# A shifted-window transformer block on eight cores: the opening order written out by hand, without matmuls of zeros

### What is the reference?

```python
x = jnp.transpose(x, (0, 2, 3, 1)); shortcut = x
xs = jnp.roll(_ln(x, norm1_g, norm1_b), (-SHIFT, -SHIFT), axis=(1, 2))
xw = xs.reshape(B, H // WS, WS, W // WS, WS, C).transpose(0, 1, 3, 2, 4, 5).reshape(-1, N, C)
qkv = (xw @ qkv_w.T + qkv_b).reshape(-1, N, 3, HEADS, HD)
...
attn = jnp.einsum('bnhd,bmhd->bhnm', q * SCALE, k) + rpb[None]
attn = attn.reshape(B, nW, HEADS, N, N) + mask[None, :, None]
attn = jax.nn.softmax(attn.reshape(-1, HEADS, N, N), axis=-1)
out = jnp.einsum('bhnm,bmhd->bnhd', attn, v).reshape(-1, N, C) @ proj_w.T + proj_b
...
x = shortcut + out
h = jax.nn.gelu(_ln(x, norm2_g, norm2_b) @ fc1_w.T + fc1_b, approximate=False)
x = x + h @ fc2_w.T + fc2_b
```

### Which lines change?

The set-up work becomes steps of its own, twelve kinds (`ONCE`), which `plan()` leaves out. The start of each engine's list is replaced by a list written by hand (`OPENING`): 116 entries for TensorE, 111 for ScalarE, 177 for DVE and 82 for POOL; what `plan()` had in it and the hand has not follows behind in the plan's order. PSUM banks stay as planned. `OPENING_WARM` sets the seven numbers of zeros to 0; the 26 and 8 at the start stay. Weight splitting is cut finer: queries and keys apart from values, fc1 apart from the projection, fc2 in two halves, with semaphores of their own. Of the six groups of bias matmuls of the first norm two stay behind the transposes, four go behind `values`, ahead of `queries_keys_45` 0. Of each mask table one copy is loaded instead of three, and the additions write the other two from it.

```diff
+    "qkv_biases_out": ("dve", 2, 370, 0),
+    "qkv_weights_hi": ("act", 4, 600, 0), "qkv_weights_lo": ("dve", 4, 660, 0),
+    "sum_tables": ("pool", 1, 3500, 0), "sum_late_tables": ("pool", 1, 3500, 0),
+    "fc1_biases_out": ("dve", 1, 370, 0),
+    "fc1_weights_hi": ("act", 2, 880, 0), "fc1_weights_lo": ("dve", 2, 960, 0),
+    "proj_weights_hi": ("act", 1, 550, 0), "proj_weights_lo": ("dve", 1, 600, 0),
+    "fc2_weights_hi": ("act", 2, 670, 0), "fc2_weights_lo": ("dve", 2, 740, 0),
...
+
+ONCE = ("qkv_biases_out", "qkv_weights_hi", "qkv_weights_lo", "sum_tables", "sum_late_tables",
+        "fc1_biases_out", "fc1_weights_hi", "fc1_weights_lo", "proj_weights_hi", "proj_weights_lo",
+        "fc2_weights_hi", "fc2_weights_lo")
...
         left -= 1
     return order, bank, before, max(ends.values()), ends, warm
 
+OPENING = {
+    "pe": [
...
+OPENING_WARM = {("s", 2, 0): 0, ("s", 0, 1): 0, ("pt", 0, 0): 0, ("pt", 4, 0): 0, ("pj", 0, 0): 0,
+    ("o", 0, 1): 0, ("pt", 4, 1): 0}
+
+
+def opened_by_hand(order, warm):
+
+
+    for engine, first in OPENING.items():
+        order[engine] = first + [step for step in order[engine] if step not in first]
+    warm.update(OPENING_WARM)
...
             sp.dma_start(rpb_sb[:, :], rpb).then_inc(bias_table_in, 16)
-            for p in range(PH):
-                sp.dma_start(score_bias[:, 0, p, :], mask[:, 0]).then_inc(bias_table_in, 16)
...
-            for p in range(PH):
-                sp.dma_start(score_bias[:, 1, p, :], mask[:, 1]).then_inc(late_table_in, 16)
...
-            def biases(dst, col, count, beta):
-
-                for n in range(count):
+            def biases(dst, col, groups, beta, full):
+
+                for n in groups:
...
-                last.then_inc(bias_full, 1)
...
-                    biases(bank(*BIAS_TILE)[:, T:], OQ, BF1, BETA1)
-                    pe.wait_ge(qkv_ready, 1)
...
+                if t == 0:
+                    pe.wait_ge(qkv_ready, 2)
+                if t == 0 and i == 0:
+                    wait_bank("ql", 1, 0)
+                    biases(bank("ql", 1, 0)[:, T:], OQ, range(2, BF1), BETA1, qkv_bias_full)
+                if t == 0 and i == 1:
+                    pe.wait_ge(qkv_bias_ready, 2)
...
+                if t == 0:
+                    pe.wait_ge(qkv_ready, 4)
...
+            def qkv_weights_hi(t, i):
+
+                cols, part = qkv_part(i), i % 2
+                if i == 0:
+                    act.wait_ge(gain_ready, 1)
+                    act.wait_ge(qkv_in, 32)
+                act.activation((wa_hi, wb_hi)[part][:, cols], (stage_a, stage_b)[part][:, cols], ID,
+                               scale=gain[:, part:part + 1]).then_inc(qkv_hi, 1)
...
+            def fc1_weights_hi(t, part):
                 act.wait_ge(gain_ready, 1)
-                act.wait_ge(qkv_in, 32)
-                for part, (hi, stage) in enumerate(((wa_hi, stage_a), (wb_hi, stage_b))):
-                    act.activation(hi[:, 0:OF1], stage[:, 0:OF1], ID, scale=gain[:, part:part + 1]
-                                   ).then_inc(qkv_hi, 1)
...
                     part, i = xtok[0][:, g, C * par:C * par + C], 2 * g + par
                     act.activation(part, part, ID, bias=shift1[0:TG, i:i + 1],
                                    scale=rstd1[0:TG, i:i + 1]).then_inc(norm1, 1)
-                if g == NPAIR - 1:
-                    qkv_weights_hi()
...
+                if t == 0:
+                    act.wait_ge(qkv_bias_ready, 1)
...
-            def fc1_weights_lo():
-                for part, (hi, lo, stage) in enumerate(((wa_hi, wa_lo, stage_a),
-                                                        (wb_hi, wb_lo, stage_b))):
-                    dve.wait_ge(fc1_hi, 2 * part + 2)
-                    weights_lo(hi, lo, stage, slice(OF1, OPJ), gain[:, 2 + part:3 + part])
-                    last = weights_lo(hi, lo, stage, slice(OPJ, NWT), W_SCALE)
-                last.then_inc(fc1_ready, 1)
...
+            def fc1_weights_lo(t, part):
+                dve.wait_ge(fc1_hi, part + 1)
+                weights_lo(*halves[part], slice(OF1, OPJ), gain[:, 2 + part:3 + part]
+                           ).then_inc(fc1_ready, 1)
...
+            def qkv_weights_lo(t, i):
+                dve.wait_ge(qkv_hi, i + 1)
+                weights_lo(*halves[i % 2], qkv_part(i), gain[:, i % 2:i % 2 + 1]
+                           ).then_inc(qkv_ready, 1)
+
+            def qkv_biases_out(t, i):
+                dve.wait_ge(qkv_bias_full, i + 1)
+                lo, hi = ((0, 2), (2, BF1))[i]
+                biased_by(bank(*(BIAS_TILE, ("ql", 1, 0))[i])[:, T + lo:], lo, hi, QKV_SCALE,
...
                                       ALU.mult, ALU.add).then_inc(norm1, 1)
-                if g == NPAIR // 2 - 1:
-                    qkv_weights_lo()
...
-                if t == 0 and i == 2:
-
-                    dve.wait_ge(bias_full, 1)
-                    biased_by(bank(*BIAS_TILE)[:, T:], 0, BF1, QKV_SCALE)
...
                 dve.tensor_reduce(row_max[:, n, :], windows(logits[:, n % PH, :]), AX.X, ALU.max
                                   ).then_inc(s_max, 1)
-                if t == 0 and n == 1:
-
-                    fc1_weights_lo()
...
+            def sum_tables(t, i):
+                pool.wait_ge(bias_table_in, 32)
+                softmax_biases(0, bias_table)
+
+            def sum_late_tables(t, i):
+                pool.wait_ge(bias_table_in, 32)
+                pool.wait_ge(late_table_in, 16)
+                softmax_biases(1, late_table)
+
+            def softmax_biases(kind, done):
+
+                for p in reversed(range(PH)):
+                    last = pool.tensor_tensor(windows(score_bias[:, kind, p, :]),
+                                              windows(score_bias[:, kind, 0, :]),
+                                              rpb_sb[:, N * p:N * p + N].unsqueeze(1)
                                               .to_broadcast([128, NW, N]), ALU.add)
-                last.then_inc(bias_table, 1)
+                last.then_inc(done, 1)
 
...
-                    softmax_biases(0)
                     return
...
                                        ALU.mult, ALU.add).then_inc(norm1, 1)
-                if t == 2 and g == NPAIR - 1:
-                    softmax_biases(1)
```

More of the change, by code:

```diff
@@ L152 @@
     "attended_lo": lambda s, i: [("attended_hi", i, s)],
-    "project": lambda s, i: [("attended_lo", 1, s), ("shortcut", i, s)],
+    "project": lambda s, i: [("attended_lo", 1, s), ("shortcut", i, s)]
+                            + [("proj_weights_lo", 0, 0)] * (s == 0),
     "shortcut": lambda s, i: [("contracted", 2, s - X_TILES)],
@@ L257, in ready @@
         for need in needs:
-            if not 0 <= need[2] < PAIRS:
+            if need[0] in ONCE or not 0 <= need[2] < PAIRS:
                 continue
@@ L473, in swin_block @@
         order, BANK, BEFORE, _, _, WARM = plan()
+        opened_by_hand(order, WARM)
         BIAS_TILE = next(tile for tile in BANK
@@ L614, in biases @@
                                             start=False, stop=True)
-                last.then_inc(bias_full, 1)
+                last.then_inc(full, 1)
             def warm_up(count):
@@ L717, in scores @@
                         pe.wait_ge(late_in, 32)
-                        biases(bank("s", first, t)[:, T:], OF1, HT, BETA2)
+                        biases(bank("s", first, t)[:, T:], OF1, range(HT), BETA2, fc1_bias_full)
                     if i == 2:
@@ L788, in hidden @@
                     wait_bank("f", n, m)
+                if m == 0 and i == 0:
+                    pe.wait_ge(fc1_ready, 2)
                 if i == 0:
@@ L1035, in fc2_weights_lo @@
-            def fc2_weights_lo():
-                dve.wait_ge(fc2_hi, 1)
-                weights_lo(w2_hi, w2_lo, stage_2, slice(0, HT * C), W_SCALE).then_inc(fc2_ready, 1)
-            def qkv_weights_lo():
-                for part, (hi, lo, stage) in enumerate(((wa_hi, wa_lo, stage_a),
-                                                        (wb_hi, wb_lo, stage_b))):
-                    dve.wait_ge(qkv_hi, part + 1)
-                    last = weights_lo(hi, lo, stage, slice(0, OF1), gain[:, part:part + 1])
-                last.then_inc(qkv_ready, 1)
@@ L1046, in biased_by, with proj_weights_lo @@
-            def biased_by(src, lo, hi, scale):
+            halves = ((wa_hi, wa_lo, stage_a), (wb_hi, wb_lo, stage_b))
+            def fc1_weights_lo(t, part):
+                dve.wait_ge(fc1_hi, part + 1)
+                weights_lo(*halves[part], slice(OF1, OPJ), gain[:, 2 + part:3 + part]
+                           ).then_inc(fc1_ready, 1)
+            def proj_weights_lo(t, i):
+                dve.wait_ge(proj_hi, 2)
+                for part in range(2):
+                    last = weights_lo(*halves[part], slice(OPJ, NWT), W_SCALE)
+                last.then_inc(proj_ready, 1)
```

253 lines of the change are left out of this document (203 added, 50 removed), and 23 rows, old and new, of the table OPENING.

### What did one profiled run look like?

The page is one execution under the profiler, slowest core; times in us unless marked ns, Lnnn a source line. Parts: engine busy times, 40 slices in busy tenths (PEclk is TensorE's granted clock), DMA queues, the critical chain, the costliest instruction groups (busy, mean ns, idle before and its releaser), DMA issues.

```text
span 413.9 us, 14281 instructions; the slowest of 8 cores (408.1 to 413.9 us)
## 1 busy us (share of the span) xinstructions
PE 381.6 (92%) x5572; PEld 256.6 (62%) x5572; DVE 286.6 (69%) x813; ACT 272.9 (66%) x580; POOL 275.7 (67%) x346
## 2 busy tenths in 40 slices
PE   5693978878899999989999999999999999999996
PEld 2572645756556765676668666766686657665553
DVE  4572577799775799678948994898289918846601
ACT  1531513545788768885888689768977796587490
POOL 6439059346649965997499849984984399457491
PEclk9686859898999999999999999999999999999999
DMA  7960200001000211020301130003000300010001
GB/s 181 310 220 2 58 3 3 3 2 46 15 2 3 61 60 60 3 57 6 118 3 24 41 118 2 6 2 120 0 4 4 118 2 4 2 60 2 28 32 60
DMA packets 5682, 19.09 MB, mean 46 GB/s; under 512 B 766, under 2 KB 2174, under 8 KB 5616
## 3 DMA queue, kind: packets, MB, share of 16 engines
q1 hardware_dynamic: 4544, 13.85, 10.2%
q10 hardware_dynamic: 1072, 4.32, 3.6%
HBM read 13.35 MB, written 4.82 MB: 44 GB/s over the span
## 4 chain that ended last, share of the span: by engine, by line
PE 77%; DVE 5%; POOL 5%; DMA 4%; issue 4%; SPq 2%; ACT 2%; ACTq 0%; DVEq 0%; POOLq 0%
PE ps L594 26%; PE ps L813 18%; PE ps L590 6%; PE ps L703 5%; PE ps L602 4%; DMA xs<-in_x_win 4%; PE ps L757 4%; PE ps L643 4%; PE ps L738 4%; PE ps L489 4%; POOL h_lo L1357 2%; PE ps L632 1%; POOL xs L1349 1%; POOL xtok L1328 1%; PE ps L633 1%
## 5 line engine op out<-in xcount | busy, mean ns | idle before, releaser
L1357 POOL TENSOR_TENSOR h_lo<-gelu,h_hi 128x392 f16<-128x392 f32 x96 | 88.5, 929 | 21.8 <-ACT h_hi L969 20.3
L1373 POOL TENSOR_TENSOR probs<-expd,row_inv 128x392 f32<-128x392 f32 x48 | 39.3, 844 | 43.1 <-DVE row_inv L1235 43.1
L969 ACT ACTIVATE gelu<-ps,bias 128x392 f32<-128x392 f32 x96 | 59.3, 618 | 4.2 <-PE ps L594 4.1
L1349 POOL TENSOR_TENSOR xs<-xs,vec 128x784 f32<-128x784 f32 (+1 forms) x32 | 36.6, 1167 | 37.5 <-DMA xs<-in_x_win 37.5
L969 ACT ACTIVATE h_hi<-ps,bias 128x392 f16<-128x392 f32 x96 | 59.7, 622 | 0.0
L813 PE MATMUL ps<-h_hi,w_hi 128*128 128x392 f16 (+1 forms) x192 | 48.2, 335 | 1.1 <-issue 0.8
L813 PE MATMUL ps<-h_lo,w_hi 128*128 128x392 f16 (+1 forms) x192 | 47.5, 329 | 1.1 <-issue 1.1
L813 PE MATMUL ps<-h_hi,w_lo 128*128 128x392 f16 (+1 forms) x192 | 47.5, 329 | 0.0
L1364 POOL TENSOR_TENSOR logits<-logits,row_max 128x392 f32<-128x392 f32 x48 | 39.5, 843 | 7.4 <-DVE row_max L1222 7.3
L1080 DVE BATCH_NORM_STATS2 stats<-ps 98x6 f32<-98x192 f32 x64 | 18.6, 350 | 32.7 <-PE ps L633 32.6
L1298 POOL TENSOR_TENSOR rstd<-var,power_sb 98x4 f32<-98x4 f32 (+1 forms) x25 | 29.8, 1192 | 12.5 <-DVE less L1091 12.5
(11 more groups left out here) (148 smaller groups left out, 1049.1 us busy)
## 6 DMA issues: line engine op xcount, KB each, us to landing
xs<-in_x_win SPq DMA_DIRECT2D x8, 588.0 KB, 4.5
out_dram<-xs SPq DMA_DIRECT2D x7, 588.0 KB, 3.0
xtok<-in_x_tok ACTq DMA_DIRECT2D x6, 588.0 KB
score_bias<-in_mask SPq DMA_DIRECT2D x6, 196.0 KB, 13.1
xtok<-in_x_tok SPq DMA_DIRECT2D x1, 588.0 KB
out_dram<-xs SPq DMA_DIRECT2D x3, 196.0 KB, 1.9
stage<-in_w_fc SPq DMA_DIRECT2D x1, 576.0 KB, 17.6
stage_a<-in_w_a SPq DMA_DIRECT2D x1, 480.0 KB, 11.5
```

Source lines behind the costliest of these rows:

```text
L969: act.activation(tile, bank("f", i, m)[:, 0:T], ACT.Gelu, bias=bias[:, BF1 + j:BF1 + j + 1], scale=1.0 / W_SCALE).then_inc(done, 1)
L1349: return pool.tensor_tensor(x1, x1, vec[:, col:col + 1].unsqueeze(2).to_broadcast(list(x1.shape)), ALU.add)
L1357: pool.tensor_tensor(h_lo[par][:, j, :], gelu[:, i % HT, :], h_hi[par][:, j, :], ALU.subtract).then_inc(low_done, 1)
L1373: pool.tensor_tensor(probs[:, par, p].rearrange("p g b n -> p (g b) n")[:, :, 0:N], expd[:, n % PH, :].rearrange("p (w n) -> p w n", n=N), ...
```

### How fast was the old version?

| | |
|---|---|
| median of two runs (415.09 and 467.2) | 441.15 us |
| the profiled execution | 415.74 us |
| its span on core 7, the slowest | 413.9 us |
| TensorE busy | 381.6 us, 92% |
| POOL, DVE, ScalarE busy | 275.7, 286.6, 272.9 us |
| mean granted TensorE clock, core 7 | 0.955 |

### What was predicted before the run?

TensorE is full from 114.83 us on, so time is won only ahead of it, where it waits for POOL and DVE. 23.2 us won less 3.8 given back is 19.4 net: 415.7 to 396 us, range 388 to 406.

### Faster or slower?

Faster: a run takes 4.6% less time than it did.

The changed kernel takes 396.23 us (median of 11 executions), the kernel before 415.18 (of 10): a ratio of 0.954, 95% interval 0.951 to 0.957. The forecast was 396.0. That the total came out so close is partly luck, since misses of both signs cancel: one step of the sum missed by 4 us, another term had its cost mainly from another cause, and the stretches from `scores` 0 of pair 1 on gave more than I took. The profiled execution took 397.79 us.

A forecast was written before the change was run, and what follows sets the result against it.

The forecast's parts named there:

- To the transposes: Up to pair 1's transposes (39.83 us before): POOL normalises pair 1 earlier, ending TensorE's wait; -6.9 us, bounds -8.4 and -3.8.
- the transfer rival: At the start, DVE's pair 1 statistics wait for their tokens and delay the first `queries_keys`: +3.1 us, 399, chance 0.08.
- To `scores` 2: From pair 1's transposes to `scores` 2 of pair 0: zeros and wait go, DVE's weights come earlier; -7.7 us, bound -5.
- To `hidden`: Stretches to `scores` 0 of pair 1, `project` and `hidden` of pair 0: -3.1, -2.5 and -3.0 us, DVE setting the floor.
- The DVE rival: Zeros only filled waits for DVE, so the stretches from 57.54 us on give nothing: +8.6 us, 405, chance 0.07.
- +2.0 for the zeros that are gone: Cost on TensorE: the 82 zeros no longer hold the clock; +2.0 us, bounds 0 and +14.5.
- Both clock rivals: Clock falls before `project` and `hidden` (411, chance 0.08), or stays low all the way to `hidden` (425, chance 0.04).
- The costs behind 114.83: After `hidden` of pair 0 starts, three `normalise_1` steps of pair 3 stand between POOL's `hidden_lo` steps: +1.0 us.
- 0.8 us at `sum_tables`: Cost in the opening: POOL's table additions run beside DVE's weight parts and share one read interface; +0.8 us.
- the forecast wrong above all: A new wait behind 130 us, since all of the gain rests on the later stretches keeping their length.
- landmarks named as signs: TensorE's predicted start times from pair 1's transposes (31 to 35 us) to `hidden` of pair 0 (92 to 99 us).
- The rival "slower": Clock stays low to `hidden`, which starts at 124.4 us; over 2% slower from three quarters at half clock; 425, chance 0.04.

The follow-up runs named there:

- e7: Changed kernel with DVE's `normed_lo_1` 1 and 2 of pair 0 ahead of the statistics of pair 1: 393.77 us, ratio 0.951.
- e3: Kernel before with only POOL's six `shortcut` steps of pairs 0 to 2 moved behind the norm of pair 1: 412.11 us, ratio 0.993.
- e9: Kernel before with POOL's six `shortcut` steps behind the norm of pair 1 and the fc1 and projection weights split earlier: 411.91 us, ratio 0.992.
- e12: Kernel before with fc1 and projection weights split earlier and POOL's six `shortcut` steps behind `subtract_max` 1 of pair 0: 405.88 us, ratio 0.976.
- e1: Kernel before without its seven planned rows of zeros, order untouched: 419.85 us, ratio 1.011.
- e5: Changed kernel with DVE's second half of the fc2 weights ahead of `projected` 0 of pair 1: 394.36 us, ratio 0.951.
- e2: Changed kernel with the seven planned rows of zeros put back: 403.27 us, ratio 0.972.

### Why was the prediction right, and where it was not?

**To the transposes: the step failed.** "I take TensorE's 32.96 as it was" was wrong: TensorE came 4.24 us later, and -6.9 became -2.6, outside the bound of -3.8. Four groups of biases moved behind `values` cost 2.41 us there (30.64 to 33.05). I wrote that none is saved, and let them be paid by an earlier start of 2.5 us. Of that 0.6 came (21.36 for 21.96). Before, the six groups and the work behind them stood so:

```profile
18.12 0.28 PE L610 MATMUL ps<-vec,stage_a 128*128 128x1 f32 x2
...
21.96 0.51 PE L594 MATMUL ps<-xna_hi,wa_hi 128*128 128x392 f16 x1
...
26.73 0.24 PE L590 MATMUL ps<-wa_hi,xna_hi 128*128 128x192 f16 x1
...
30.12 0.21 PE L703 MATMUL ps<-k_hi,q_full 32*49 32x49 f16 x4
```

In the changed kernel the biases begin 0.65 us later (18.77 for 18.12), and the two groups that are left take some 1.9 us where two took 1.2 before, at the lower clock. Then TensorE waits 0.63 us for DVE:

```profile
14.67 1.52 DVE L1239 SCALAR_TENSOR_TENSOR wa_lo<-stage_a,gain,wa_hi 128x512 f16<-128x512 f32 x1 [2.62 <-ACT wa_hi L1057]
16.11 0.74 DVE L1239 SCALAR_TENSOR_TENSOR wb_lo<-stage_b,gain,wb_hi 128x512 f16<-128x512 f32 x1
...
18.48 1.66 DVE L1294 BATCH_NORM_STATS2 stats<-xtok 98x6 f32<-98x192 f32 x6
20.17 1.04 DVE L1390 TENSOR_TENSOR xna_lo<-ps,xna_hi 128x392 f16<-128x392 f32 x2
```

The statistics (1.66 us, named in the step and not charged) stand ahead of `xna_lo`, but on this core only that last wait is theirs; e7, which moves them, starts `queries_keys` 1.1 us earlier on the median core. The remaining 2.4 us are longer stretches of the same work: `queries_keys` takes 5.98 us for 4.77, and from 33.05 to the transposes 4.15 for 2.84, at lower clock. Why the clock is lower there is open; no zeros were taken out in this step. The statistics had no wait for their transfer at 18.48: the transfer rival falls.

**To `scores` 2: right, -7.7 of -7.7**, and in the main for the reason given: DVE had `k_lo` ready (e3, e9 and e12 show the weights as the thread that held it). Two smaller misses cancel in it: the transposes took 1.06 us instead of 1.99, now at full clock, and the biases 4.64 instead of 3.69, as the clock fell among them. What I added, that taking out the zeros alone would give nothing here, held in e1; that it would cost 5 us later I had not seen.

**To `hidden`: right in kind, each term small by 0.6 to 1.1 us.** At -3.1 and -3.6 the two DVE-bound stretches came to my maxima of 3.05 and 3.7; the one ahead of them, at -4.2, went just past its bound of 4.1. The DVE rival (405) falls by e12 and by the rows; that DVE is the floor there holds.

**The clock: +2.0 for the zeros that are gone is not to be found as such.** Between `queries_keys` of pair 1 and `hidden` the clock was 0.92 on average (7.55 x 0.76 + 14.70 x 0.88 + 24.24 x 1.00, over 46.49 us), and those stretches gave more than forecast. Where 30 zeros left ahead of `scores` 2, the biases lost the 1.0 us above. The larger loss to the clock is in the first step, where no zeros left. Both clock rivals fall for this kernel; e1 shows their mechanism at work in the old order. The Trainium skill (TensorE: Matmul & The Clock Gate, What's actually happening) has half rate as the default that activity lifts. The rows of e1 agree, at 0.81 and 0.84 where less was issued.

**The costs behind 114.83: right sign, in the main another cause.** I charged 1.0 us to the `normalise_1` steps among `hidden_lo`; 3.4 came, and 2.3 of it is the wait behind the fc2 weights, which only cores with the long instruction have. The mis-sized term is the collision: I priced it at 0.8 us at `sum_tables`, where it did come (1.52 for 0.74 on DVE), and not at the fc2 weights, which the change puts beside `hidden_lo`. About 1 us is left. It stands on the other cores too (299.4 to 300.1 us, median core before 298.3) and mostly stays in e5 (median core 299.1). In e2 it is not there, with the same `normalise_1` steps, so these are not shown to cost anything, and what does is open. A wait of the kind that was to make the forecast wrong above all is there in small:

```profile
294.56 0.21 PE L913 MATMUL ps<-k_lo,q_full 32*49 32x49 f16 x4 [1.05 <-issue]
```

It is 0.9 to 1.3 us on all eight cores, and the kernel before has none over 0.7 at that place. On core 7 others are gone in exchange (1.12 us at 186.1 before). The Trainium skill (SBUF — State Buffer, Who interferes with whom) calls the shared interface an exclusive lock that a DVE instruction with two SBUF inputs and a GpSimd instruction that reads SBUF contend for, the second blocked until the first is through. The rows agree that it blocks rather than slows (5.37 us for POOL's row against 5.36 alone), and show more than one instruction's wait: up to the whole of POOL's row.

**The sum.** To `hidden`: 21.3 won, where 20.4 were forecast with the clock's and `sum_tables`' cost taken off. Behind it: 2.4 more lost. That is 17.9 for 19.4 in the profiled execution, 397.8 us, and 396.2 in the median; the forecast was made against the profiled execution, so that its 396.0 meets the median is luck.

**The marks.** Of the landmarks named as signs three missed: the transposes at 37.2 (31 to 35 was named), `scores` 2 at 42.9 (37 to 41) and `queries_keys` of pair 1 at 47.1 (41 to 45), all by the first step. `project` (69.3), `hidden` (93.6), DVE's share and the clock came as named; the length of the rest did not. The rival "slower" also had its threshold wrong: by its own sum three quarters of the work at half clock start `hidden` at 114.4 us, which is no change, and 2% slower needs nearly all of it.
